# A vision-transformer layer on one core: probabilities turned in two half-height products per block, and the first application of the second attention on four quadrants of the array

## The chip, the cores and the metric

The kernel runs on one core of one Trainium2 chip. The metric is the device time of one execution in microseconds (us); the times given are medians of several runs. TensorE does the matrix products, VectorE (DVE), ScalarE (ACT) and GpSimd (POOL) do the rest, and SyncE (SP) issues most transfers.

## The reference

Sixteen images of 3 x 128 x 128 become 64 tokens of 192 numbers each. Two attention blocks with 12 heads follow, a GELU layer between them, and a quantised linear layer at the end:

```
t = patches(x) @ w_patch + b_patch
q, k, v = split(layernorm(t) @ w_qkv)                     # 12 heads of 64
t = concat(softmax(q k^T / 8) v) @ w_out + b_out + t
t = gelu(layernorm(t) @ w_ff1 + b_ff1) @ w_ff2 + b_ff2 + t
# second attention, 12 heads of 16, heads mixed before and after the softmax
a = softmax(mix(q2 k2^T, W_l) + b_l);  a = mix(a, W_w) + b_w
a = a + lamb * (3 (a - I) a + a);      out = a v2
h = t + concat(out) @ W_proj + b_proj
h = h + int8_linear(round(layernorm(h) / 0.02)) 
```

## The kernel before

The tokens are cut into 8 tiles of 128 tokens, which is two images (i = 0, 1) of 64 tokens each. Each tile passes through some twenty stages, and the stages of up to four tiles are interleaved. Every engine works through one queue whose order is written out by hand, stage call by stage call, at the end of its block; engines meet only through semaphores. TensorE's queue holds filler products (`keep_warm`) in its first and last part.

Three stages turn a matrix of probabilities so that the key index lies on the partitions. `flip_probs` (first attention) turns `p1`, one transposition of 128 x 128 per pair of heads, six in a tile, into the two PSUM banks of `a2_psum`, three to a bank. `flip_mprobs` turns `p2` in eight transpositions of 128 x 96, and `flip_mixed` turns `a_f` in six of 128 x 128, both into `b2_psum`. After each of them ACT copies bank 0 to SBUF and DVE copies bank 1 (`pt_copy`, `r_copy`, `at_copy`), and each copy waits for a semaphore of its own bank. Each transposition is one instruction of TensorE with its weight load; a product of 32-bit numbers is two instructions with two loads.

`attend` and `scores` are 24 products on 64 x 64 parts, and they go round all four quadrants of the array. `apply_once` is also 24 products of 64 x 64 parts with 16 moving columns, but head `hd` always reads rows `hd` and writes rows `hd`, so it uses two quadrants, and all results are in bank 0. `z_blocks` on DVE adds `v_part` to these results (two operations of 64 x 192) and writes `zd`, for which `apply_twice` waits.

In PE's queue `flip_probs` of tile t+2 and `flip_mprobs` of tile t stand close together, mostly behind `patch`, and each waits for the result of POOL's `softmax1` and `softmax2`, which POOL computes one behind the other. `mix2` follows `flip_mprobs` by way of `r_copy`; `flip_mixed` follows `mix2` by way of ACT's `a_copy`; `apply_once` follows `flip_mixed` by way of `at_copy`. ACT's `pt_copy` of tile 0 stands behind `weight_hi(5)`, which waits for the many small transfers counted by `back_loaded`.

Of the kernel before, what the change touches and what calls it, by code (L numbers as in the profile page):

```python
# [75 lines left out]
def vit_layer(nc, x, w_patch, w_qkv, w_out, w_ff1, w_ff2, mw_qkv, mw_proj, f_weight, w_l, b_l, w_w, b_w,  # L76
              row_vectors, lam, channel_vectors, b_ff1, out):
    with ExitStack() as ctx:
# [6 lines left out]
        def hi_lo(name, shape):  # L85
# [47 lines left out]
        pt_f = sb("pt_f", [P, PAIRS, P])  # L133
# [21 lines left out]
        r_f = sb("r_f", [HALF + 1, 2, CHUNKS2 // 2, P])  # L155
        a_f = sb("a_f", [P, HEADS, CHUNKS2, MC2])
        at_f = sb("at_f", [P, PAIRS, P])
# [27 lines left out]
                 "shifted_ready exp_ready row_sum_ready row_inv_ready p1_ready o_done out_done t2_ready t2_stats_ready "  # L185
# [5 lines left out]
                 "mrow_inv_ready p2_ready remixed_done a_ready u_done zd_ready "  # L191
# [100 lines left out]
        def _(pool):  # L292
# [106 lines left out]
            norm1(*step_args(2))  # L399
            mixing()  # L400
            carry1(*step_args(2)); norm2(*step_args(1)); v_share(*step_args(0))
            carry3(*step_args(0)); carry2(*step_args(1)); softmax1(*step_args(2))
            softmax2(*step_args(0)); norm3(*step_args(1)); norm1(*step_args(3))
            carry1(*step_args(3)); v_share(*step_args(1)); norm2(*step_args(2))
            carry2(*step_args(2)); norm4(*step_args(0)); carry4(*step_args(0))
            carry3(*step_args(1)); softmax2(*step_args(1)); softmax1(*step_args(3))
            norm3(*step_args(2)); norm1(*step_args(4)); carry1(*step_args(4))
            norm2(*step_args(3)); norm4(*step_args(1)); v_share(*step_args(2))
            carry3(*step_args(2)); carry4(*step_args(1)); carry2(*step_args(3))
            softmax1(*step_args(4)); softmax2(*step_args(2)); norm3(*step_args(3))  # L410
            norm1(*step_args(5)); carry1(*step_args(5)); norm2(*step_args(4))
            v_share(*step_args(3)); carry3(*step_args(3)); carry2(*step_args(4))
            norm4(*step_args(2)); carry4(*step_args(2)); softmax1(*step_args(5))
            softmax2(*step_args(3)); norm3(*step_args(4)); norm1(*step_args(6))
            carry1(*step_args(6)); norm2(*step_args(5)); carry2(*step_args(5))
            v_share(*step_args(4)); carry3(*step_args(4)); norm4(*step_args(3))
            carry4(*step_args(3)); softmax1(*step_args(6)); softmax2(*step_args(4))
            norm3(*step_args(5)); norm1(*step_args(7)); carry1(*step_args(7))
            norm2(*step_args(6)); v_share(*step_args(5)); carry3(*step_args(5))
            norm4(*step_args(4)); softmax1(*step_args(7)); carry4(*step_args(4))  # L420
            carry2(*step_args(6)); softmax2(*step_args(5)); norm3(*step_args(6))
            norm2(*step_args(7)); v_share(*step_args(6)); norm4(*step_args(5))
            carry3(*step_args(6)); carry2(*step_args(7)); carry4(*step_args(5))
            softmax2(*step_args(6)); norm3(*step_args(7)); norm4(*step_args(6))
            v_share(*step_args(7)); carry3(*step_args(7)); carry4(*step_args(6))
            softmax2(*step_args(7)); norm4(*step_args(7)); carry4(*step_args(7))

        @block.scalar
        def _(act):
# [39 lines left out]
            def pt_copy(t, done, prev):  # L469
                hi_part(S["pt_done"][0], three(bank(a2_psum, 0, HB * P)), S["o_done"], S["pt_ready"][0], pt_f[:, 0:HB, :], done, prev)  # L470
# [55 lines left out]
            def r_copy(t, done, prev):  # L526
                hi_part(S["r_done"][0], bank(b2_psum, 0, BANK)[0:HALF], S["remixed_done"], S["r_ready"][0],
                        flat(r_f[0:HALF, 0, :, :]), done, prev)

            def a_copy(t, done, prev):  # L530

                act.wait_ge(S["remixed_done"], done)
                freed(act, S["at_done"][1], prev)
                nc.scalar.activation(a_f[:, :, :, :].rearrange("p h c m -> p c h m"), remixed.rearrange("p c (h m) -> p c h m", m=MC2), ACT.Copy).then_inc(S["a_ready"], 1)

            def at_copy(t, done, prev):
                hi_part(S["at_done"][0], three(bank(b2_psum, 0, HB * P)), S["c_done"], S["at_ready"][0], at_f[:, 0:HB, :], done, prev)
# [14 lines left out]
            weight_hi(3, wo_hi[:, :, :], wo_f[:, :, :])  # L552
            act.wait_ge(vectors_loaded, 16 * 4)
            weight_hi(4, w1_hi[:, :, :], w1_f[:, :, :])
            exp1(*first)
            v_copy(*first)
# [9 lines left out]
            exp1(*step_args(2)); exp_table(*step_args(1)); v_copy(*step_args(2))  # L566
# [808 lines left out]
```

## Time and profile before

| | us |
|---|---|
| median of 3 runs | 271.91 (271.87 to 272.53) |
| the profiled execution's own time | 272.22 |
| its span, first to last instruction | 270.4 |
| PE busy | 250.4 (93%) |
| DVE busy | 180.8 (67%) |
| ACT busy | 139.0 (51%) |
| POOL busy | 76.5 (28%) |
| mean granted clock of TensorE | 0.994 of full speed |

Busy time is the time in which at least one instruction of the engine runs. PE's instructions overlap each other, so what one of them costs is not its duration but the distance between the starts of neighbours; for a run of n equal instructions that is (duration of the run - duration of one) / (n - 1). The last column of a group of lines is idle time ahead of it and what ended it.

### The profile page before, as it was taken

To read this page: it belongs to the slowest core of one execution; us is meant where nothing else is said; L and a number is where in the kernel's file an instruction comes from. 1 tells how busy PE (TensorE), PEld (TensorE's weight loads), DVE (VectorE), ACT (ScalarE), POOL (GpSimd) and SP (SyncE) were. 2 spreads that over 40 slices of the span, in tenths; PEclk is the share of its full clock that TensorE was granted. 3 is DMA by queue.
4 is the path that set the end of the run, shared out by engine and by line. 5 is a ranking of instruction groups with operands and counts; after the bars stand their busy time and mean duration, and the time that the engine had idled before them with its cause. 6 is when DMAs were issued, how large, how long until landed. Compare 5 with 4: busy or idle time off the path is not lost.

```text
span 270.4 us, 8621 instructions
## 1 busy us (share of the span) xinstructions
PE 250.4 (93%) x3584; PEld 199.5 (74%) x3584; DVE 180.8 (67%) x430; ACT 139.0 (51%) x335; POOL 76.5 (28%) x138
## 2 busy tenths in 40 slices
PE   8889699899999999999999999999998898799887
PEld 5466487796887889968897889787966766675553
DVE  4477368775777787678675876887679757647223
ACT  1473349259374746646496353864468447172110
POOL 1101220623514251126214332154116221403301
PEclk9999899999999999999999999999999999999999
DMA  5993400100100002000200000000000000000000
GB/s 168 390 402 98 116 4 0 61 4 2 36 24 2 4 4 75 4 2 1 74 2 4 0 17 2 4 2 15 4 5 0 17 0 2 18 2 1 15 2 16
DMA packets 5841, 10.82 MB, mean 40 GB/s; under 512 B 1738, under 2 KB 3242, under 8 KB 5802
## 3 DMA queue, kind: packets, MB, share of 16 engines
q1 hardware_dynamic: 5370, 9.78, 10.5%
q8 instruction: 28, 0.46, 0.7%
q10 hardware_dynamic: 432, 0.49, 0.6%
q14 instruction: 11, 0.09, 0.1%
HBM read 9.48 MB, written 0.79 MB: 38 GB/s over the span
## 4 chain that ended last, share of the span: by engine, by line
PE 56%; DVE 13%; SPq 9%; issue 8%; POOL 8%; ACT 5%; DMA 1%; POOLq 0%; DVEq 0%; ACTq 0%
PE b_psum L952 12%; PE a_psum L990 9%; PE a_psum L952 7%; PE b_psum L1130 4%; PE b_psum L990 3%; POOL p L324 3%; PE b_psum L1159 2%; PE b_psum L1135 2%; PE a_psum L957 2%; PE a_psum L1024 2%; SPq L249 2%; PE b_psum L1143 2%; PE a_psum L947 2%; POOL p L350 2%; SPq L271 2%
## 5 line engine op out<-in xcount | busy, mean ns | idle before, releaser
L308 POOL TENSOR_TENSOR ve<-mv,eps_c 128x1 f32<-128x1 f32 x32 | 6.3, 196 | 82.6 <-DVE mv L656 82.5
L324 POOL TENSOR_TENSOR p<-e,row_inv 128x768 f32<-128x768 f32 x8 | 11.8, 1474 | 40.0 <-DVE row_inv L738 40.0
L990 PE MATMUL a_psum<-h1s_hi,wqkv_hi 128*128 128x128 f16 x96 | 21.1, 220 | 0.2
L990 PE MATMUL a_psum<-h1s_rest,wqkv_lo 128*128 128x128 f16 x96 | 21.0, 219 | 0.0
L990 PE MATMUL a_psum<-h1s_lo,wqkv_hi 128*128 128x128 f16 x96 | 21.0, 219 | 0.0
L990 PE MATMUL a_psum<-h1s_rest,wqkv_hi 128*128 128x128 f16 x96 | 21.0, 219 | 0.0
L990 PE MATMUL a_psum<-h1s_hi,wqkv_lo 128*128 128x128 f16 x96 | 21.0, 219 | 0.0
L952 PE MATMUL a_psum<-w_f,gl 128*128 128x192 f32 x96 | 17.4, 331 | 2.4 <-ACT gl L485 2.4
L310 POOL TENSOR_TENSOR rs<-ve,minus_half_c 128x1 f32<-128x1 f32 x32 | 17.7, 554 | 2.5
L952 PEld LDWEIGHTS a_psum<-w_f,gl 128*128 128x128 f32 x96 | 15.4, 190 | 3.6 <-ACT gl L485 2.7
L315 POOL TENSOR_TENSOR t_b<-t,rows_b 128x192 f32<-128x192 f32 x16 | 9.5, 593 | 29.1 <-DVE t L679 29.1
L957 PE MATMUL b_psum<-warm_in 128*128 128x384 f16 x80 | 16.6, 357 | 1.1 <-DVE warm_in L613 1.1
L952 PE MATMUL a_psum<-wp_f,x_f 128*128 128x192 f32 x96 | 17.2, 329 | 0.1
L485 ACT ACTIVATE gl<-a_psum,b_c 128x128 f32<-128x128 f32 x48 | 13.5, 368 | 6.3 <-PE a_psum L990 6.3
L952 PE MATMUL b_psum<-mix_f,r_f 97*128 97x96 f32 x128 | 16.0, 278 | 0.6 <-DVE r_f L668 0.5
L952 PEld LDWEIGHTS a_psum<-wp_f,x_f 128*128 128x128 f32 x96 | 15.6, 190 | 1.0 <-issue 1.0
L952 PEld LDWEIGHTS b_psum<-mix_f,r_f 97*128 97x128 f32 x128 | 14.9, 191 | 1.7 <-ACT r_f L450 0.6
L439 ACT ACTIVATE h<-a_psum,channels_c 128x128 f32<-128x128 f32 (+1 forms) x32 | 12.8, 457 | 5.6 <-PE a_psum L980 5.4
L957 PE MATMUL a_psum<-warm_in 128*128 128x384 f16 x80 | 15.2, 326 | 0.0
L512 ACT ACTIVATE mkw_rest<-b_psum,wl_c 128x128 f32<-128x128 f32 x48 | 13.2, 381 | 2.6 <-PE b_psum L1112 2.6
L450 ACT ACTIVATE pt_f<-a_psum 128x384 f32<-128x384 f32 x8 | 3.9, 489 | 20.4 <-PE a_psum L1044 20.4
L952 PEld LDWEIGHTS b_psum<-v_react,at_f 64*64 64x64 f32 x384 | 12.0, 135 | 2.2 <-issue 2.2
(188 smaller groups left out, 788.5 us busy)
## 6 DMA issues: line engine op xcount, KB each, us to landing
x_f<-in_x SPq DMA_DIRECT2D x7, 384.0 KB, 3.5
wqkv_f<-in_w_qkv SPq DMA_DIRECT2D x3, 768.0 KB, 9.3
w_f<-in_w_ff SPq DMA_DIRECT2D x1, 768.0 KB, 10.3
out_h<-res SPq DMA_DIRECT2D x8, 96.0 KB, 1.6
mw_f<-in_mw_qkv SPq DMA_DIRECT2D x1, 704.0 KB
wp_f<-in_w_patch SPq DMA_DIRECT2D x2, 288.0 KB, 4.2
wo_f<-in_w_out SPq DMA_DIRECT2D x1, 576.0 KB, 9.0
w_f<-in_w_ff SPq DMA_DIRECT2D x1, 576.0 KB, 11.3
```

Source lines behind the costliest of these rows:

```text
L249: sp.dma_start(dst, src).then_inc(LOADED[n][0], 16)
L308: nc.gpsimd.tensor_tensor(ve[:, :], mv[:, 1:2], eps_c[:, :], ALU.add).then_inc(ve_ready, 1)
L310: nc.gpsimd.tensor_tensor(rs[:, :], ve[:, :], minus_half_c[:, :], ALU.pow).then_inc(rs_ready, 1)
L315: nc.gpsimd.tensor_tensor(dst[:, :], src[:, :], bias[:, :], ALU.add).then_inc(dst_ready, 1)
L324: nc.gpsimd.tensor_tensor(p1[:, :, :].rearrange("p (a b) m -> p b a m", b=2), e1_banks, inv.to_broadcast([P, 2, PAIRS, TOKENS]), ALU.mult) ...
L439: last = nc.scalar.activation(hh[0:rows, block, :], ps[0:rows, block * P:(block + 1) * P], ACT.Identity, bias=shift[0:rows, block:block + ...
L485: last = nc.scalar.activation(gl[:, HB * j + a, :], bank(a2_psum, j, HB * P)[:, P * a:P * (a + 1)], ACT.Gelu, bias=b1_c[:, HB * j + a:HB * ...
L512: nc.scalar.activation(mkw_rest[:, g, :], b1_psum[:, 1, 0:P], ACT.Identity, scale=wl_c[:, HEADS + g:HEADS + g + 1])
L952: return nc.tensor.matmul(dst, a, b, start=first, stop=last)
L957: nc.tensor.matmul(bank(psum, 0, 2 * DIM), warm_in[:, 0:P], warm_in[:, :], start=True, stop=True)
L990: last = nc.tensor.matmul(ps, left, right, start=(n == 0), stop=(n == len(steps) - 1))
L1130: nc.tensor.matmul(mixed[toks, b, :, :], mq_f[:, 0, toks], mkw[:, b * H6:(b + 1) * H6, toks], start=False, stop=False)
```

## The change

Every transposition of the three flips becomes two: one for the 64 rows (tokens) of each image, with a 64 x 64 part of the identity, and image i writes bank i. One semaphore stands for the whole flip, so both copies begin after its last product. The arrays in SBUF are laid out by image. In `apply_once` head `hd` of image `i` now writes rows `(hd + i) % 2` of bank `hd`, which goes round all four quadrants, and `z_blocks` becomes four operations of 64 x 96. The orders of all four queues are written anew, with the same stages in them; most stages move by one or two places.

```diff
 # gpsimd: both waits for the flips' semaphores
-                freed(pool, S["pt_done"][1], prev)
+                freed(pool, S["pt_done"], prev)
...
 # scalar (ACT); DVE's three copies change in the same way
             def pt_copy(t, done, prev):
-                hi_part(S["pt_done"][0], three(bank(a2_psum, 0, HB * P)), S["o_done"], S["pt_ready"][0], pt_f[:, 0:HB, :], done, prev)
+                hi_part(S["pt_done"], bank(a2_psum, 0, HB * P), S["o_done"], S["pt_ready"][0], flat(pt_f[:, 0, :, :]), done, prev)
...
             def r_copy(t, done, prev):
-                hi_part(S["r_done"][0], bank(b2_psum, 0, BANK)[0:HALF], S["remixed_done"], S["r_ready"][0],
-                        flat(r_f[0:HALF, 0, :, :]), done, prev)
+                hi_part(S["r_done"], by_chunk(bank(b2_psum, 0, BANK)[0:HALF]), S["remixed_done"], S["r_ready"][0],
+                        r_f[0:HALF, :, 0:TOKENS], done, prev)
...
 # vector (DVE), z_blocks; other_rows(hd, i) is the 64 rows at (hd + i) % 2 * 64
                 for hd in range(2):
                     rows = slice(hd * TOKENS, (hd + 1) * TOKENS)
-                    last = nc.vector.tensor_tensor(zd[rows, :, :, hd * D2:(hd + 1) * D2].rearrange("p i a d -> p (i a) d"),
-                                                   b2_psum[rows, 0, 0:DIM].rearrange("p (k d) -> p k d", d=D2),
-                                                   v_part[rows, t % 2].rearrange("p i a d -> p (i a) d"), ALU.add)
+                    for i in range(TILE_IMAGES):
+                        last = nc.vector.tensor_tensor(zd[rows, i, :, hd * D2:(hd + 1) * D2],
+                                                       b2_psum[other_rows(hd, i), hd, i * HALF:(i + 1) * HALF].rearrange("p (a d) -> p a d", d=D2),
+                                                       v_part[rows, t % 2, i], ALU.add)
...
 # tensor (PE)
             def flip_probs(t, done, prev):
...
-                for j in range(2):
-                    for a in range(HB):
-                        pair = HB * j + a
-                        last = nc.tensor.transpose(bank(a2_psum, j, HB * P)[:, a * P:(a + 1) * P],
-                                                   p1[:, 2 * pair:2 * pair + 2, :].rearrange("p h m -> p (h m)"), ident[:, :])
-                    last.then_inc(S["pt_done"][j], 1)
+                for a in range(PAIRS):
+                    for i in range(TILE_IMAGES):
+                        toks = slice(i * TOKENS, (i + 1) * TOKENS)
+                        last = nc.tensor.transpose(a2_psum[:, i, a * TOKENS:(a + 1) * TOKENS],
+                                                   p1[toks, 2 * a:2 * a + 2, :].rearrange("p h m -> p (h m)"), ident[toks, toks])
+                last.then_inc(S["pt_done"], 1)
...
 # flip_mprobs: 8 -> 16 products, flip_mixed: 6 -> 12, in the same way
...
             def apply_once(t, done, prev):
...
                         for hd in range(2):
                             rows, place = slice(hd * TOKENS, (hd + 1) * TOKENS), (i * PAIRS + a) * D2
-                            last = fp32_product(b2_psum[rows, 0, place:place + D2], at_f[rows, a, toks], v_react[rows, t % 2, i, a, :])
+                            last = fp32_product(b2_psum[other_rows(hd, i), hd, place:place + D2], at_f[rows, i, a, :], v_react[rows, t % 2, i, a, :])
...
 # orders, some places: DVE, tile 1
             blocks_lo(5, mw_lo, mw_f, mw_hi)
-            v_copy(*step_args(1))
             dve.wait_ge(back_loaded, 16 * BACK_LOADS)
             split_bias()
+            v_copy(*step_args(1)); softmax1(*step_args(1)); front_sum(*step_args(0))
...
 # ACT: exp1 and v_copy of tile 0 now stand ahead of weight_hi(4)
...
 # PE: five of the early fillers now stand ahead of the first patch
+            early_filler(0); early_filler(1); early_filler(2)
+            early_filler(3); early_filler(4)
             patch(*first)
```

## Rows read from the trace of the kernel before

**Rows 1.** The page, part 1: busy time, share of the span, instructions.
```profile
PE 250.4 (93%) x3584; PEld 199.5 (74%) x3584; DVE 180.8 (67%) x430; ACT 139.0 (51%) x335; POOL 76.5 (28%) x138
```
**Rows 2.** Busy time by stretch: its length, PE, PEld, DVE, ACT, POOL, clock, DMA.
```profile
72.00:205.00 133.00, 130.58 (x2102) 109.26 (x2101) 97.71 (x237) 77.02 (x195) 42.29 (x75) 1.00 0.05 14
205.00:270.40 65.40, 56.01 (x678) 41.00 (x674) 36.06 (x86) 24.70 (x64) 18.12 (x31) 1.00 0.02 8
```
**Rows 3.** Groups of PE and PEld instructions, whole span: busy us, mean ns of one.
```profile
L952 PE MATMUL b_psum<-v_react,at_f 64*64 64x16 f32 x384 | 12.6, 206 | 0.3 <-DVE at_f L668 0.2
L1143 PE MATMUL b_psum<-ident,p 128*96 128x128 f32 x64 | 8.5, 276 | 1.3 <-POOL p L350 0.7 <-DVE res L843 0.5
L952 PE MATMUL a_psum<-pt_f,v_f 64*64 64x64 f32 x384 | 7.9, 230 | 2.5 <-ACT pt_f L450 2.1 <-DVE pt_f L668 0.3
L1044 PE MATMUL a_psum<-ident,p 128*128 128x128 f32 x48 | 6.7, 275 | 0.9 <-POOL p L324 0.6 <-DVE h L679 0.3
...
L952 PE MATMUL b_psum<-at_f,zd 128*32 128x64 f32 x192 | 5.4, 223 | 0.5 <-DVE zd L814 0.4
...
L952 PEld LDWEIGHTS b_psum<-mix_f,r_f 97*128 97x128 f32 x128 | 14.9, 191 | 1.7 <-ACT r_f L450 0.6 <-issue 0.6
L1044 PEld LDWEIGHTS a_psum<-ident,p 128*128 128x128 f32 x48 | 5.3, 140 | 1.7 <-POOL p L324 1.2 <-issue 0.5
L980 PEld LDWEIGHTS a_psum<-ident,xn 128*64 128x64 f32 x16 | 1.9, 117 | 0.1
```
**Rows 4.** PE's timeline, 100 to 110 us: start, us, engine, line, ..., count.
```profile
100.25 0.82 PE L1044 MATMUL a_psum<-ident,p 128*128 128x128 f32 x6
...
101.52 1.05 PE L1143 MATMUL b_psum<-ident,p 128*96 128x128 f32 x8
102.50 0.93 PE L952 MATMUL a_psum<-pt_f,v_f 64*64 64x64 f32 x48
...
109.58 1.57 PE L952 MATMUL b_psum<-v_react,at_f 64*64 64x16 f32 x48
```
**Rows 5.** PE's timeline, at 117 us.
```profile
117.21 0.34 PE L1126 MATMUL b_psum<-bias_rows,ones_rows 2*128 2x384 f16 x2
```
**Rows 6.** Timeline of PE and POOL, 127 to 131 us.
```profile
127.41 1.52 POOL L350 TENSOR_TENSOR p<-e,mrow_inv 128x768 f32<-128x768 f32 x1
...
127.98 0.82 PE L1044 MATMUL a_psum<-ident,p 128*128 128x128 f32 x6
...
128.98 1.08 PE L1143 MATMUL b_psum<-ident,p 128*96 128x128 f32 x8 [0.19 <-POOL p L350]
```
**Rows 7.** DVE's timeline, 107 to 110 us.
```profile
107.15 1.49 DVE L782 TENSOR_TENSOR mkw<-b_psum,wl_c 128x1280 f32<-128x1280 f32 x1
...
108.89 0.55 DVE L668 COPY at_f<-b_psum 128x384 f32<-128x384 f32 x1
```
**Rows 8.** Groups of DVE instructions, whole span: busy us, mean ns of one.
```profile
L814 DVE TENSOR_TENSOR zd<-b_psum,v_part 64x192 f32<-64x192 f32 x16 | 5.7, 353 | 5.0 <-PE b_psum L952 4.9
...
L668 DVE COPY pt_f<-a_psum 128x384 f32<-128x384 f32 x8 | 4.4, 552 | 4.6 <-PE a_psum L1044 4.5
```
**Rows 9.** Timeline of the last tile, 252 to 262 us.
```profile
253.21 0.59 ACT L450 ACTIVATE r_f<-b_psum 96x512 f32<-96x512 f32 x1 [5.48 <-PE b_psum L1143]
253.64 0.69 DVE L668 COPY r_f<-b_psum 96x512 f32<-96x512 f32 x1 [1.36 <-PE b_psum L1143]
254.47 2.00 PE L952 MATMUL b_psum<-mix_f,r_f 97*128 97x96 f32 x16 [0.22 <-DVE r_f L668]
...
258.99 1.57 PE L952 MATMUL b_psum<-v_react,at_f 64*64 64x16 f32 x48
...
260.60 0.72 DVE L814 TENSOR_TENSOR zd<-b_psum,v_part 64x192 f32<-64x192 f32 x2 [1.76 <-PE b_psum L952]
261.38 0.68 PE L952 MATMUL b_psum<-at_f,zd 128*32 128x64 f32 x24 [0.39 <-DVE zd L814]
```
**Rows 10.** Timeline of the start, 29 to 52 us.
```profile
29.57 1.38 ACT L432 ACTIVATE mw_hi<-mw_f 128x1408 f16<-128x1408 f32 x1 [5.39 <-DMA mix_in<-in_b_w]
...
31.42 1.37 PE L952 MATMUL a_psum<-pt_f,v_f 64*64 64x64 f32 x48 [2.12 <-ACT pt_f L450]
...
51.12 0.56 DVE L668 COPY pt_f<-a_psum 128x384 f32<-128x384 f32 x1
```

More of the change, by code:

```diff
@@ L1058, in attend @@
                                 rows, down = slice(hd * TOKENS, (hd + 1) * TOKENS), (hd + a) % 2 * DH
-                                last = fp32_product(a2_psum[down:down + DH, hd, place], v_f1[rows, i, a, :], pt_f[rows, a, toks])
+                                last = fp32_product(a2_psum[down:down + DH, hd, place], v_f1[rows, i, a, :], pt_f[rows, i, a, :])
                 last.then_inc(S["o_done"], 1)
@@ L1253, in _ @@
-            flip_probs(*step_args(2)); flip_mprobs(*step_args(0)); tr3(*step_args(1))
-            attend(*step_args(2)); mqkv(*step_args(1)); mix2(*step_args(0))
-            project_out(*step_args(2)); flip_mixed(*step_args(0)); tr1(*step_args(3))
-            mscores(*step_args(1)); apply_once(*step_args(0)); queries(*step_args(3), 0)
-            queries(*step_args(3), 1); tr2(*step_args(2)); apply_twice(*step_args(0))
-            keys(*step_args(3)); mproject(*step_args(0)); scores(*step_args(3))
@@ L1259, in _ @@
-            mlp_up(*step_args(2), 0); mlp_up(*step_args(2), 1); values(*step_args(3))
-            tr4(*step_args(0)); mlp_down(*step_args(2)); patch(*step_args(4))
-            ffn(*step_args(0)); flip_probs(*step_args(3)); tr3(*step_args(2))
-            flip_mprobs(*step_args(1)); attend(*step_args(3)); mix2(*step_args(1))
-            mqkv(*step_args(2)); flip_mixed(*step_args(1)); tr1(*step_args(4))
-            project_out(*step_args(3)); apply_once(*step_args(1)); queries(*step_args(4), 0)
@@ L1277, in _ @@
-            mlp_down(*step_args(4)); patch(*step_args(6)); ffn(*step_args(2))
-            flip_probs(*step_args(5)); flip_mprobs(*step_args(3)); attend(*step_args(5))
-            tr3(*step_args(4)); mix2(*step_args(3)); tr1(*step_args(6))
-            project_out(*step_args(5)); mqkv(*step_args(4)); flip_mixed(*step_args(3))
-            queries(*step_args(6), 0); queries(*step_args(6), 1); keys(*step_args(6))
-            tr2(*step_args(5)); apply_once(*step_args(3)); scores(*step_args(6))
-            apply_twice(*step_args(3)); mscores(*step_args(4)); mproject(*step_args(3))
@@ new lines, in _ @@
+            mlp_down(*step_args(2)); patch(*step_args(4)); ffn(*step_args(0))
+            flip_probs(*step_args(3)); tr3(*step_args(2)); flip_mprobs(*step_args(1))
+            attend(*step_args(3)); mix2(*step_args(1)); mqkv(*step_args(2))
+            tr1(*step_args(4)); flip_mixed(*step_args(1)); project_out(*step_args(3))
+            apply_once(*step_args(1)); queries(*step_args(4), 0); queries(*step_args(4), 1)
+            keys(*step_args(4)); tr2(*step_args(3)); apply_twice(*step_args(1))
@@ new lines, in _ @@
+            tr4(*step_args(3)); patch(*step_args(7)); ffn(*step_args(3))
+            flip_probs(*step_args(6)); flip_mprobs(*step_args(4)); attend(*step_args(6))
+            mix2(*step_args(4)); tr3(*step_args(5)); tr1(*step_args(7))
+            project_out(*step_args(6)); mqkv(*step_args(5)); flip_mixed(*step_args(4))
+            queries(*step_args(7), 0); queries(*step_args(7), 1); keys(*step_args(7))
+            tr2(*step_args(6)); apply_once(*step_args(4)); scores(*step_args(7))
+            mscores(*step_args(5)); apply_twice(*step_args(4)); values(*step_args(7))
```

449 lines of the change are left out of this document (228 added, 221 removed).

## The prediction

> **What bounds the kernel now.** I read the page first. PE is busy 93% of the span and the next engine, DVE, 67% [rows 1]; the reader is to see one engine near its limit and none close behind. Busy time by stretch then shows where this holds. From 72 to 205 us PE is busy 130.6 of 133 us while DVE has 97.7 [rows 2]. This is the dense stage: almost five cycles of 27.7 us (`flip_probs` starts at 100.25 in one and at 127.98 in the next [rows 4, 6]), and nearly every us taken out of PE's work should come off the time, unless an order in another queue keeps PE waiting. From 205 to 270 us only two or three tiles are left, PE's gaps are filled with filler products, and what counts is the chain from stage to stage. Before 72 us the chain is set by loads and set-up work: PE's `attend` of tile 0 starts at 31.42 and had waited 2.12 us for ACT's `pt_copy`, which stood behind `mw_hi`, which had waited 5.39 us for small transfers [rows 10]. Neither moves, so the flip of tile 0 can become as short as it likes.
>
> The groups of PE lines give the durations, and PE's timeline the paces, which are the real prices. Of the flips, 6 transpositions take 0.82 us from 100.25, so their pace is (0.82 - 0.275) / 5 = 0.109 us, and 8 take 1.05 us, a pace of (1.05 - 0.276) / 7 = 0.111 us [rows 3, 4]. `attend`, on four quadrants, has 48 instructions in 0.93 us: (0.93 - 0.230) / 47 = 0.0149. `apply_once`, on two quadrants, has 48 in 1.57 us: (1.57 - 0.206) / 47 = 0.0290 [rows 3, 4]. Each quadrant thus takes an instruction per 0.058 to 0.060 us in both stages, although one moves 64 columns and the other 16: the load of 64 columns of 32-bit weights sets this pace, and quadrants work beside each other.
>
> **The change, part by part, for one tile.**
>
> *apply_once.* Same 48 instructions, same loads, four quadrants in the order in which `attend` takes them, and bank `hd` for rows `hd` as there. Price: `attend`'s pace. Saved: 48 x (0.0290 - 0.0149) = 0.68 us. Bounds: 0 if two quadrants stay the limit, and 0.43 if the narrow products keep the pace of `apply_twice` ((0.68 - 0.223) / 23 = 0.020 us [rows 3, 9]). I take 0.68, because `attend`'s loads have exactly this shape.
>
> *The flips.* 20 transpositions become 40, with half the moving columns. A half moves 64 columns instead of 128, so 0.109 becomes 0.055 us if moving is the limit. Its weight load still has 128 columns. A load in a transposition lasts 117 ns at 64 columns and 140 at 128, which is 0.36 ns per column; the plain 32-bit load of 128 columns lasts 191 [rows 3]. So a load for transposing should occupy a half array no longer than about 0.046 to 0.058 us, and the half costs 0.055 to 0.06 us, like an instruction on one quadrant. Then the question is whether the two halves run beside each other. The trace has no transposition on 64 rows. Its nearest row is the pair of bias products, which lie on different row groups, fill all 128 columns and write different banks: both end within 0.34 us where one lasts 331 ns, so they do run beside each other [rows 5]. The four quadrants show the same for 32-bit loads. So my price is 0.058 / 2 = 0.029 us for a half. `flip_probs`: 12 x 0.029 = 0.35 against 0.66, saves 0.31 us. `flip_mprobs`: 16 x 0.029 = 0.46 against 0.88, saves 0.42. `flip_mixed` saves 0.31 like the first. Bounds of a half: 0.027 (half of a moving time of 0.055) and 0.109 (a half costs what a whole does).
>
> *Switches.* From the start of the last of the 8 transpositions (101.52 + 1.05 - 0.276 = 102.29) to the start of `attend` it is 0.21 us, 0.10 more than the pace [rows 4]: going from the whole array to quadrants costs 0.10 us. The flips used to run in the same shape as their neighbours `patch`, `tr1` and `project_out`; now one such switch is added ahead of `flip_probs` and one behind `flip_mixed`, +0.19 us per tile, and up to two more where `tr3` stands between the two flips. The Trainium skill, TensorEngine Tiling (Array Packing), Key Properties, says that a change of the tiling mode drains TensorE, which speaks against this change; the trace agrees, at the 0.10 us just read. If a switch cost nothing, the sum for PE would be 0.19 us per tile better.
>
> *z_blocks.* 384 columns take DVE 552 ns and 192 take 353 [rows 8], 1.04 ns per column and some 154 ns fixed, so 96 columns take 0.25 us and four of them 1.0 against 0.72 us: +0.3 us between `apply_once` and `apply_twice`. In the dense stage queries and keys of another tile lie between these two on PE and hide it; in the last tile nothing does.
>
> *The copies.* ACT's copy used to start after half of the flip (3 x 0.109 = 0.33 us), now after all of it (0.35): no change. DVE's used to start after all, and starts 0.3 to 0.4 us sooner. The copies have as many columns as before; `r_copy` writes pieces of 64, which I cost at nothing.
>
> *Orders.* Stages move by a place or two. `split_bias` now runs ahead of DVE's `v_copy` of tile 1, which brings that tile's probabilities forward by some 0.4 us, but DVE's `pt_f` at 51.12 stands behind work that waits for `patch` [rows 10], so `attend` of tile 1 gains nothing. The filler products ahead of the first `patch` lie under the wait for a bias vector's transfer. I cost the orders at nothing, with 1.5 us either way for the range: PE's waits in the dense stage add up to 133 - 130.6 = 2.4 us, more cannot be taken out, and as much might come in.
>
> PE's work falls by 0.68 + 0.31 + 0.42 + 0.31 - 0.19 = 1.53 us per tile, 12 us for eight.
>
> **What reaches the end.** In the dense stage (tiles 0 to 4) `flip_probs` starts at 127.98 and `flip_mprobs` only at 128.98, after POOL's second softmax, which follows the first back to back [rows 6]. A shorter `flip_probs` only lengthens that wait; its new switch lies in it too. So it gains 0. `flip_mixed` gains little: `apply_once` behind it starts at 109.58, just after DVE's `at_f` at 108.89 + 0.55, and that stands behind the key blocks of 1.49 us, which are paced by `mqkv` and not by the flip [rows 4, 7]. I count 0, its switch included. `flip_mprobs` gains 0.42, since all behind it moves up, less 0.1 in two of the five cycles. `apply_once` gains 0.68. Sum: 5 x (0.68 + 0.42) - 0.2 = 5.3 us.
>
> In the last part: for tile 7, `mix2` at 254.47 waited for DVE's `r_f`, which began 0.43 us after ACT's [rows 9], so -0.42; `flip_mixed` by way of DVE's copy -0.31; `apply_once` -0.68; `z_blocks` +0.3: -1.1. For tile 5, whose `apply_once` stands ahead of tile 7's GELU layer: -0.42 - 0.21 - 0.68 + 0.3, and -0.2 for `flip_probs` of tile 7: -1.2. For tile 6, whose later stages lie behind the key blocks of tile 7: -0.4. Sum: 2.7 us. Up to 72 us: 0.
>
> Total -8.0 us. The span goes from 270.4 to 262.4, and the profiled execution's own time from 272.2 to 264.2. That execution is 0.3 above the median of the runs, so the median goes from 271.9 to 263.9; I say 264.0.
>
> **Rivals.**
>
> *Orders swallow half* (chance 0.14). Speaks for it: DVE has 97.7 us of work in the 133 us [rows 2], and its waits for the flips and key blocks lie close ahead of PE's. Against: 1.5 us less per cycle of 27.7 still leaves PE with 26, DVE with 20.5. Half of 8.0 is 4: 268.
>
> *The halves do not run beside each other* (0.11). A half costs 0.058: the flips take 12, 16 and 12 x 0.058 = 0.70, 0.93 and 0.70 us, 0.13 more than before in all, with 0.2 to 0.3 for switches. `apply_once` stays. On the path: 5 x (0.68 - 0.05) + 2 x 0.4, less the switches, some 3 us: 269.
>
> *Slower: a half transposition costs as much as a whole one* (0.08). The place is the weight load of 128 columns, still there twice. 40 x 0.109 = 4.4 us against 2.2, +2.2 per tile, -0.68 for `apply_once`, +0.2 switches: +1.7 per tile, over the six tiles that count +10 us: 282. It decides from a pace s with 40 s + 0.2 = 2.2 + 0.68, s = 0.067 us. Against it: a load for transposing lasts 140 ns, not 191, and paces of 0.109 are explained by moving 128 columns.
>
> *Narrow products have a floor of their own* (0.03). With the 0.020 us of `apply_twice`, `apply_once` saves 0.43: seven times 0.25 less, 265.7. The Trainium skill, TensorE: Matmul & The Clock Gate, Back-to-back issue gap, gives about 25 ns as the least distance of two products; by that `apply_once` would save only some 0.2 us. The trace disagrees at `attend`'s 14.9 ns, and the measurement decides.
>
> **How the numbers follow.** The forecast itself has 0.64, and its own range is 261 to 266.5: upwards 1.5 us for the orders and 1 for longer waits, downwards 3 of the 4 us of PE's saving that I counted as hidden. The range 260 to 271 takes in the rivals at 268, 269 and 265.7 and leaves out 282 and tails, about 0.15. A time within 0.3% of 271.91, about what a measurement of this kernel can tell, is 271.1 to 272.7. Faster: 0.62 of the forecast, 0.12 of the first rival, 0.07 of the second, 0.03 of the last, 0.84, less a little for orders that do harm: 0.83. Same: 0.06. Slower: 0.08 of the third and 0.03 of the rest: 0.11.
>
> **What would show it.** In the changed profile: `apply_once` 0.9 us long instead of 1.57 on its 48; flips with 12, 16 and 12 instructions in about 0.6, 0.7 and 0.6 us from first start to last end, the two of a pair starting close together; 0.1 us more to the next stage behind `flip_mixed`; waits ahead of `flip_mprobs` longer by 0.2 to 0.3 us; four operations of some 250 ns in `z_blocks`; `patch` to `patch` in the dense stage some 26.6 us instead of 27.7. The prediction is wrong if a half's pace is above 0.05 us, if PE's waits between 72 and 200 us grow by more than 3 us, or if the start, up to DVE's `pt_f` of tile 1 at 51.12, moves.

## The result, and the profile after

The changed kernel takes 267.59 us (median of 4 runs, 266.43 to 269.92) against 271.89 us for the kernel before (4 runs, 271.51 to 272.53) in the same job: a ratio of 0.988, 95% interval 0.984 to 0.992. It is faster, by 4.3 us between the medians and by 3.3 us by the ratio; the prediction had 7.9. The time lies inside the range of 260 to 271, but the gain is about half of what was forecast, by the ratio less than half. The profiled execution took 268.67 us over a span of 266.9.

The page first: busy time by engine, then the granted clock of PE in 40 slices (the digit 7 is a slice of lower clock). It answers to [rows 1].

```profile
PE 241.7 (91%) x3744; PEld 188.6 (71%) x3744; DVE 182.6 (68%) x446; ACT 138.6 (52%) x335; POOL 76.4 (29%) x138
...
PEclk9999999999999999999999999999999997999999
```

Busy time by stretch, the dense stage and the last part, as [rows 2] (after the engines: mean granted clock, DMA share, GB/s):

```profile
71.00:201.30 130.30, 124.33 (x2202) 102.19 (x2202) 99.24 (x247) 76.72 (x195) 42.34 (x75) 1.00 0.05 15
201.30:266.90 65.60, 54.42 (x725) 38.17 (x722) 36.41 (x92) 24.74 (x64) 18.07 (x31) 0.97 0.03 8
```

In the dense stage PE now has 130.3 - 124.3 = 6.0 us of idle time, against 2.4 before. The stage became 2.7 us shorter while PE's work in it fell by 6.3 us. More than half of what PE saved there is now waiting. What it waited for, with the total, the number of waits and the longest, from 72 to 202 us, first before:

```profile
PE b_psum L980 <- DVE xn L661: 0.7, 3, 0.3
PE b_psum L1143 <- POOL p L350: 0.7, 3, 0.3
```

then after:

```profile
PE b_psum L1153 <- POOL p L358: 1.7, 4, 0.7
PE b_psum L989 <- DVE xn L669: 0.9, 2, 0.6
PE b_psum L961 <- DVE r_f L676: 0.9, 2, 0.5
PE b_psum L961 <- DVE zd L823: 0.8, 1, 0.8
PE a_psum L989 <- DVE xn L669: 0.4, 1, 0.4
```

Of the 3.6 us more, 1.0 are POOL's `softmax2` ahead of `flip_mprobs`, which the prediction had counted as lost. The others are new: 0.9 for `r_f` ahead of `mix2`, 0.8 for `zd`, 0.6 for `xn` and 0.3 for a copy of ACT.

The groups of the changed instructions, and what PE waited for ahead of them (busy us, mean ns, idle before), as [rows 3, 8]:

```profile
L961 PE MATMUL b_psum<-v_react,at_f 64*64 64x16 f32 x384 | 7.1, 207 | 1.0 <-DVE at_f L676 1.0
L961 PE MATMUL b_psum<-at_f,zd 128*32 128x64 f32 x192 | 5.4, 223 | 3.0 <-DVE zd L823 2.9
L1153 PE MATMUL b_psum<-ident,p 64*96 64x64 f32 x128 | 5.2, 221 | 2.2 <-POOL p L358 2.0 <-DVE res L852 0.2
L1053 PE MATMUL a_psum<-ident,p 64*128 64x64 f32 x96 | 4.7, 231 | 0.3 <-DVE h L687 0.3
...
L1053 PEld LDWEIGHTS a_psum<-ident,p 64*128 64x128 f32 x96 | 3.7, 139 | 2.0 <-issue 1.2 <-POOL p L332 0.8
...
L823 DVE TENSOR_TENSOR zd<-b_psum,v_part 64x96 f32<-64x96 f32 x32 | 8.1, 254 | 3.0 <-PE b_psum L961 2.7
```

PE's timeline of one cycle, which answers to [rows 4]:

```profile
99.25 0.59 PE L1053 MATMUL a_psum<-ident,p 64*128 64x64 f32 x12
100.13 0.41 PE L989 MATMUL b_psum<-ident,xn 128*128 128x128 f32 x2 [0.29 <-DVE xn L669]
100.47 0.65 PE L1153 MATMUL b_psum<-ident,p 64*96 64x64 f32 x16
101.05 0.93 PE L961 MATMUL a_psum<-pt_f,v_f 64*64 64x64 f32 x48
...
108.64 0.89 PE L961 MATMUL b_psum<-v_react,at_f 64*64 64x16 f32 x48
```

The unit prices of the prediction hold. A half transposition has a pace of (0.59 - 0.231) / 11 = 0.033 us in `flip_probs` and (0.65 - 0.221) / 15 = 0.029 in `flip_mprobs` (forecast 0.029), and `apply_once` takes 0.89 instead of 1.57 us, saving the forecast 0.68. Behind `flip_mixed` the next stage starts 0.15 us after the start of the last product, 0.12 above the pace, where the prediction had 0.10 for a switch. So the gain did not fail on TensorE but in waits. Ahead of `apply_twice` PE now waits 2.9 us for `zd`, in tiles 0, 5 and 7; only the first of these lies in the dense stage. Here is tile 0, first DVE, then PE:

```profile
83.91 0.96 DVE L796 TENSOR_REDUCE mrow_max<-b_psum 128x12 f32<-128x768 f32 x1
84.91 0.96 DVE L800 TENSOR_TENSOR e<-b_psum,mrow_max 128x768 f32<-128x768 f32 x1
85.78 1.05 DVE L823 TENSOR_TENSOR zd<-b_psum,v_part 64x96 f32<-64x96 f32 x4
```

```profile
83.23 0.89 PE L961 MATMUL b_psum<-v_react,at_f 64*64 64x16 f32 x48
85.74 0.39 PE L989 MATMUL a_psum<-ident,xn 128*128 128x128 f32 x2
86.89 0.62 PE L961 MATMUL b_psum<-at_f,zd 128*32 128x64 f32 x21 [0.76 <-DVE zd L823]
```

`apply_once` ends at 84.12. `z_blocks` starts only at 85.78, because it stands on DVE behind `shift2` of the next tile (`mrow_max` and `e` here). A faster `apply_once` cannot bring it forward, and its four pieces end 0.3 us later than two would.

The last tile, as [rows 9]: both copies of `r_f` now start together, at 250.71, and `apply_twice` waits for `zd`:

```profile
250.71 0.69 DVE L676 COPY r_f<-b_psum 96x512 f32<-96x512 f32 x1 [0.94 <-PE b_psum L1153]
...
256.72 1.06 DVE L823 TENSOR_TENSOR zd<-b_psum,v_part 64x96 f32<-64x96 f32 x4 [1.09 <-PE b_psum L961]
```

```profile
255.77 0.89 PE L961 MATMUL b_psum<-v_react,at_f 64*64 64x16 f32 x48 [0.32 <-DVE at_f L676]
...
257.84 0.68 PE L961 MATMUL b_psum<-at_f,zd 128*32 128x64 f32 x24 [0.74 <-DVE zd L823]
```

The digit 7 of the clock is a second thing. By stretch, columns as above:

```profile
219.00:221.00 2.00, 0.83 (x30) 0.41 (x23) 1.92 (x6) 1.66 (x5) 0.00 (x0) 1.00 0.00 0
221.20:222.00 0.80, 0.75 (x26) 0.64 (x27) 0.58 (x2) 0.01 (x1) 0.00 (x0) 0.97 0.00 0
222.00:223.50 1.50, 1.50 (x16) 1.50 (x14) 0.00 (x0) 1.48 (x2) 0.00 (x0) 0.50 0.00 0
223.50:225.20 1.70, 1.70 (x10) 1.53 (x9) 0.15 (x1) 1.15 (x5) 0.00 (x0) 0.50 0.00 0
```

From 222 to 225.2 us PE works at half its clock, 1.2 GHz, one microsecond after a stretch in which it had been busy 0.83 of 2.0 us while it waited for `zd` of tile 5. The kernel before has its own such stretch, at 31.7 to 35.1 us. The runs of one kernel sort by their mean granted clock: the changed one takes 266.5 us at 1.00 (2 runs), 268.7 at 0.994 and 269.9 at 0.987 (one run each); the one before takes 270.6 at 1.00 (19 of 35 runs of the next job) and 272.2 at 0.994 (16). From one of these clocks to the next lower it is 1.2 to 2.2 us. Each of the two profiled executions has one such stretch, so the 3.6 us between them are not the clock's. At equal full clock the change is worth 4.1 us, so the clock alone does not explain the missing 3.8. (In the ratios of this text each kernel's most disturbed executions, over 1.5% above its fastest, are left out; medians are over all.)

### The profile page after: what moved, and what is told of

It is laid out like the page before. It is cut to its first block, busy times and chain, and to the rows that moved or that the text cites. A ratio compares the mean times of both kernels' runs of the same rounds, so it can differ in the third digit from the quotient of the medians.

```text
span 266.9 us, 8956 instructions
## 1 busy us (share of the span) xinstructions
PE 241.7 (91%) x3744; PEld 188.6 (71%) x3744; DVE 182.6 (68%) x446; ACT 138.6 (52%) x335; POOL 76.4 (29%) x138
## 4 chain that ended last, share of the span: by engine, by line
PE 42%; DVE 17%; issue 13%; POOL 10%; SPq 9%; ACT 8%; DMA 1%; POOLq 0%; DVEq 0%; ACTq 0%
PE b_psum L961 9%; PE a_psum L999 8%; PE a_psum L961 6%; PE b_psum L999 3%; POOL p L358 3%; POOL p L332 3%; PE b_psum L1139 3%; SPq L257 2%; PE a_psum L966 2%; DVE mrow_max L796 2%; ACT mkw_rest L520 2%; POOL h_b L323 2%; DVE zd L823 2%; SPq L288 2%; PE b_psum L1144 2%
## 5 line engine op out<-in xcount | busy, mean ns | idle before, releaser
L966 PE MATMUL b_psum<-warm_in 128*128 128x384 f16 x80 | 17.5, 372 | 1.1 <-DVE warm_in L621 1.1
L966 PE MATMUL a_psum<-warm_in 128*128 128x384 f16 x80 | 15.9, 327 | 0.0
L966 PEld LDWEIGHTS b_psum<-warm_in 128*128 128x128 f16 x80 | 8.3, 110 | 7.5 <-issue 3.3
```

Of the source, the lines that this page charges most:

```text
L966: nc.tensor.matmul(bank(psum, 0, 2 * DIM), warm_in[:, 0:P], warm_in[:, :], start=True, stop=True)
```

## The experiments

All times are medians over the runs of one job, beside the kernel before in the same job; intervals are at 95%. "At full clock" is the median of the runs with a granted clock of 1.00. The kernel before took 271.43, 271.89, 271.95 and 271.07 us in the four jobs, and 270.4 to 270.7 at full clock.

**Products or orders.** Four kernels put the parts back one by one. The first has both new products with all orders of before.

> Both new kinds of products, all four queues in the order of the kernel before. Theory W (waits for DVE): PE's work falls by 1.5 us per tile as in the changed kernel, and most of what apply_once gives is lost again in the wait for z_blocks, whatever the order, so the time is near the changed kernel's 267.6, within 1.5 us. Theory O (the new orders do harm): with the old orders the full saving comes through, 264 to 265. Theory O' (the new orders are needed): the old ones leave 269.5 or more.

The second has the three turnings new, `apply_once` and `z_blocks` old, orders of before:

> Only the three flips in halves, apply_once and z_blocks as before, old orders. Forecast of the record for this part: flip_mprobs 0.42 us in the dense stage five times less 0.2, and 1.9 us in the last part: -3.8, so 268.1. Theory W: the gain of flip_mprobs is mostly lost to waits for DVE's xn and r_f in the dense stage, the last part gives its 1.5: 270 to 270.5.

The third has `apply_once` and `z_blocks` new, the turnings old, orders of before:

```diff
-last = fp32_product(b2_psum[rows, 0, place:place + D2], at_f[rows, a, toks], ...)
+last = fp32_product(b2_psum[other_rows(hd, i), hd, place:place + D2], at_f[rows, a, toks], ...)
```

> Only apply_once on four quadrants, with the four operations of z_blocks, flips as before, old orders. Forecast of the record for this part: 5 x 0.68 in the dense stage and 0.8 in the last part: -4.2, so 267.7. Theory W: apply_twice waits for z_blocks, which is no sooner than before, so most of it is lost: -1 to -1.5, 270.5 to 271.

The fourth has old products and new orders:

> The products, copies and z_blocks of the kernel before, in the four new orders. Theory W: orders alone are worth within 1 us, 271 to 272.9. Theory O: 2 us or more slower than before, 274 or more. Theory O': they are faster by themselves, 270.5 or less.

| kernel | median | ratio, interval | at full clock | clocks seen |
|---|---|---|---|---|
| both, old orders | 270.64 | 0.993, 0.990 to 0.997 | none | .994 to .969 |
| turnings, old orders | 273.0 | 0.991, 0.986 to 0.997 | 267.4 | 1.00 x2, .987 x2, .981 x2, .975 x6 |
| `apply_once`, old orders | 272.3 | 1.001, 0.998 to 1.005 | 270.7 | 1.00 x4, .994 x7, .987 |
| neither, new orders | 271.78 | 1.000, 0.996 to 1.004 | 269.8 | 1.00 x2 and lower x10 |

At full clock the turnings are worth 3.2 us, near their forecast of 3.8, the orders 0.8, and `apply_once` with the old orders nothing: 270.7 against 270.6, where the sum has 4.2. Some of these rest on two runs. The kernel with both products and old orders missed its range (266.1 to 269.1) by its median; none of its runs had the full clock, and the four at 0.994 are at 269.0, where the changed kernel's one is at 268.7. The spread is wide. The kernel with the turnings alone reached 0.975 in half its runs, 6 us above its best. Two questions remained: where does `apply_once`'s time go, and what calls the low clock?

**z_blocks.** The first kernel is the changed one with `z_blocks` in two operations, both reading bank 0; half of what `apply_once` writes is left out of the sum.

> The changed kernel with the sum of z_blocks in two operations of 64 x 192 as before, both of which read bank 0; half of what apply_once now leaves in bank 1 is left out of the sum, so the output is not the reference's. It prices the four operations alone. Theory W (the 0.65 us that apply_once saves in the dense stage is lost in apply_twice's wait for zd, which stands on VectorE behind other work): with z_blocks 0.33 us shorter in each tile, apply_twice starts up to 0.33 us earlier in the tiles where it waits, at most 8 x 0.33 = 2.6 us in all, and some 1 to 2 us of it are left at the end: 265 to 265.5 us in an undisturbed run against 266.5. Rival P (the wait is that of the order on VectorE and not of the operations' length; z_blocks begins late): no more than 0.5 us, 266 to 266.5. Both count runs of equal granted clock.

At full clock 265.1 us (2 runs; median of all 268.57, ratio 0.979, 0.975 to 0.984), 1.4 less than the changed kernel. Its row shows that the operations alone changed:

```profile
L822 DVE TENSOR_TENSOR zd<-b_psum,v_part 64x192 f32<-64x192 f32 x16 | 5.6, 353 | 2.8 <-PE b_psum L960 2.7
```

`apply_twice` came nearer to `apply_once` by 0.33 us in tiles 0, 5 and 7, by 0.1 to 0.15 in tiles 1 to 3, and not at all in tiles 4 and 6. In the traces the dense stage, from `flip_mprobs` of tile 0 to that of tile 5, is 0.7 us shorter (136.05 against 136.76). The prediction's "+0.3, hidden in the dense stage" is not hidden in all tiles. The other half of the 1.4 us lies in tiles 5 and 7, where the sum had it.

The second moves `z_blocks` on DVE, and computes everything:

```diff
-at_copy(0); h1_split(3); shift2(1); z_blocks(0); q_copy(3)
+at_copy(0); h1_split(3); z_blocks(0); q_copy(3); shift2(1)
...
-q_copy(4); norm2(3); z_blocks(1)
+z_blocks(1); q_copy(4); norm2(3)
```

> The changed kernel with z_blocks moved ahead on VectorE in two tiles: tile 0's ahead of shift2 of tile 1, tile 1's ahead of q_copy of tile 4 and norm2 of tile 3. Nothing else is changed and nothing is left out. Theory W: apply_twice of tiles 0 and 1 waited 0.8 and 0.3 us for zd, so it starts earlier by 0.5 to 0.8 and 0.3; the end comes 0.5 to 1 us earlier at equal granted clock, 265.5 to 266. Rival: what stood ahead of z_blocks (the shift of the second softmax, the copy of the queries) is then late itself, and scores, mscores or flip_mprobs of the next tile waits as long as was won: no change within 0.3 us, 266.3 to 266.7.

266.2 us at full clock (1 run), 267.49 median (ratio 0.985, 0.981 to 0.988). By time alone this decides nothing: it lies between the two ranges. The traces do. DVE's timeline of tile 0, then PE's:

```profile
85.61 1.06 DVE L823 TENSOR_TENSOR zd<-b_psum,v_part 64x96 f32<-64x96 f32 x4 [0.29 <-PE b_psum L961]
87.37 0.56 DVE L678 TENSOR_SCALAR q_f<-a_psum 128x384 f32<-128x384 f32 x1 [0.70 <-PE a_psum L999]
87.85 0.95 DVE L796 TENSOR_REDUCE mrow_max<-b_psum 128x12 f32<-128x768 f32 x1
```

```profile
84.67 0.89 PE L961 MATMUL b_psum<-v_react,at_f 64*64 64x16 f32 x48
87.17 0.39 PE L989 MATMUL a_psum<-ident,xn 128*128 128x128 f32 x2
87.49 0.68 PE L961 MATMUL b_psum<-at_f,zd 128*32 128x64 f32 x24
```

`z_blocks` now waits for `apply_once` itself, and PE waits for nothing: `apply_twice` follows 2.82 us after `apply_once` started instead of 3.65. That is the whole 0.83 us of tile 0. Then 0.33 us of it goes back in a wait for `k_f`, which DVE copies later; tile 1 gains 0.17, and the dense stage is 0.6 us shorter. So the wait in tile 0 was the order on DVE, and theory W holds with its rival true for two fifths of tile 0's gain.

The third does the same to the kernel that has `apply_once` alone and old orders, in tiles 0, 1 and 2:

> The kernel before with apply_once and z_blocks as changed and the three turnings as before (the run that came out at 270.7 us at full clock, no faster than before), with z_blocks ahead on VectorE in three tiles: tile 0's ahead of shift2 of tile 1, tile 1's and 2's ahead of norm2 of tiles 3 and 4, which waits there 0.93 us for the root from GpSimd. Theory W: the trace without this had a gain of 0.68 us at each apply_once and a loss of 0.57, 1.02 and 1.02 at apply_twice of tiles 0, 1 and 2; z_blocks no longer being late, about 2 us of it come back: 268.3 to 269.3 at full clock. Rival (the four-part product is only worth what PE saves and PE is not what sets the pace there): 270.2 to 270.8.

270.23 us (ratio 0.996, 0.994 to 0.999), at full clock 270.1 against 270.7 without the move and 270.7 for the kernel before in this job: 0.6 us instead of the 2 expected, a miss that ends beside the rival's range. ACT's timeline shows who took tile 0's part, and PE's who waited:

```profile
88.39 0.84 ACT L529 ACTIVATE e<-e 128x768 f32<-128x768 f32 x1 [1.68 <-DVE e L797]
...
90.37 0.36 ACT L455 ACTIVATE c_f<-b_psum 96x256 f32<-96x256 f32 x1
```

```profile
90.88 0.89 PE L958 MATMUL b_psum<-mp_f,c_f 96*128 96x192 f32 x4 [0.99 <-ACT c_f L455]
```

In the old order ACT runs `exp2` of tile 1 ahead of `c_copy` of tile 0. With `shift2` now behind `z_blocks`, `exp2` is late and `c_copy` and `mproject` with it: `apply_twice` started 0.57 us sooner, and from there to `mproject` it took 1.40 us longer. In tiles 3 and 6 `apply_once` stands ahead of a stage that waits anyway (`scores` for `k_f`, `mscores`), and its gain ends there.

**Fillers.** These put products on zeros into the idle places of the changed kernel. The first had a mistake: two fillers ahead of `mlp_down` of tile 6, of which the first must wait until the values of tile 7 are copied.

```diff
+early_filler x3; attend(0) ... +early_filler; project_out(0)
+late_filler(0); late_filler; mlp_down(6)
+late_filler x3; apply_twice(5) ... +late_filler x2; mlp_down(7)
+late_filler; ffn(5) ... +late_filler; apply_once(6) ... +late_filler; apply_twice(7)
```

> The changed kernel with products on zeros (fillers) added in the places where TensorE stood idle for 0.7 to 1.8 us: three ahead of attend of tile 0, one ahead of project_out of tile 0, two ahead of mlp_down of tile 6, three more ahead of apply_twice of tile 5, two ahead of mlp_down of tile 7, one each ahead of ffn of tile 5, apply_once of tile 6 and apply_twice of tile 7. Theory C (each stretch at 1.2 GHz follows idle time of TensorE in the thin parts and costs 1.5 to 2 us, and the changed kernel has more such stretches than the one before): the executions come out at one time, with a granted clock of 1.00, at 266.3 to 267.2, where the changed kernel itself has them at 266.5 to 270. Rival (the stretches come whatever TensorE does): granted clocks of 0.97 to 0.99 and times of 268 to 270 in half the executions as before, and 0.3 to 0.8 us on top for the fillers that come out late.

270.56 us (ratio 0.996), a miss: PE stood 3.03 us at those two fillers, and in the profiled execution the clock fell 1.2 us after the end of that wait. The clocks were 0.994 in ten runs and 1.00 in two. The same with `z_blocks` earlier took 269.89, also outside its range; its five runs at full clock are at 268.3:

> The changed kernel with both edits, the fillers and z_blocks earlier in tiles 0 and 1. If theories W and C hold together: 265.3 to 266.3 in nearly all executions, the fastest of all. If only the clock matters, the same as with the fillers alone. If neither, 268 to 270 in half of them.

Without those two fillers, and with four ahead of `attend` of tile 0:

> The changed kernel with fillers as in the run before, without the two ahead of mlp_down of tile 6 (they had waited for the copy of tile 7's values and cost 2.5 us of their own) and with four ahead of attend of tile 0. Theory C: runs with a granted clock of 1.00 are most of them, and the time is 266.5 to 267.3, where the changed kernel itself spreads over 266.5, 268.7 and 269.9 by its granted clock of 1.00, .994 and .987. Rival (stretches come whatever is filled in): the same spread as without, and 0.3 to 0.6 us on top.

267.36 us (266.56 to 267.73; ratio 0.983, 0.980 to 0.986), with a clock of 1.00 in all 6 runs, as theory C has it. With `z_blocks` earlier as well:

> The same fillers and z_blocks earlier in tiles 0 and 1. The time of the run with the fillers less the 0.67 us that tiles 0 and 1 were seen to gain (0.50 and 0.17 in the trace of the run with z_blocks earlier alone): 265.7 to 266.6 at a granted clock of 1.00. If what was gained there comes back as a wait further on: no more than 0.2 us below the run with the fillers.

265.76 us (265.31 to 266.32; ratio 0.978, 0.975 to 0.981), the fastest kernel here that computes the whole reference. From the start of `attend` of tile 0 to the last `ffn` the trace is 0.7 us shorter than without the move, as expected. More than that cannot be put down to the move: in the traces the rest lies ahead of `attend` of tile 0, where the two kernels are the same, and that start lies anywhere between 30.1 and 31.9 us in the profiled executions of this text. And the turnings alone with old orders, eight fillers in the last part and six at the start:

> The kernel before with the three turnings as changed and apply_once as before (267.4 us at a granted clock of 1.00, 270.7 at .987, 273.4 at .975, where half its executions lay), with fillers in its idle places: five ahead of attend of tile 0, one ahead of project_out of tile 1, nine in the last part. Theory C: granted clock 1.00 or .994 in nearly all executions and a median of 267.4 to 269, that is 4 us below the 273.0 of the same kernel without fillers. Rival: the same spread, median 272 to 274.

268.64 us (ratio 0.989, 0.984 to 0.993), clocks 1.00 x4 and .994 x2, 4.4 us below the 273.0 without. The stretches 26 to 37 us of that kernel without fillers, then of the one with them:

```profile
26.00:30.00 4.00, 2.11 (x21) 1.23 (x19) 1.36 (x5) 0.44 (x1) 2.27 (x4) 1.00 0.58 182
30.00:33.50 3.50, 2.08 (x50) 1.77 (x51) 0.38 (x1) 1.78 (x4) 0.12 (x1) 0.54 0.01 4
33.50:37.00 3.50, 3.40 (x21) 2.79 (x20) 1.60 (x4) 1.72 (x6) 0.00 (x0) 0.50 0.00 0
```

```profile
26.00:30.00 4.00, 3.61 (x32) 2.51 (x31) 1.36 (x5) 0.72 (x1) 2.25 (x4) 1.00 0.57 150
30.00:33.50 3.50, 2.26 (x58) 1.47 (x56) 1.24 (x3) 2.42 (x6) 0.53 (x1) 1.00 0.15 58
```

With PE busy 2.1 of 4 us the clock fell for the next 7 us; with 3.6 of 4 it stayed. So fillers in idle places keep the clock up, and that much of theory C holds. Its other half, that each stretch follows idle time, does not. Here is a later one of the kernel without fillers:

```profile
240.00:242.00 2.00, 1.79 (x33) 1.15 (x32) 0.71 (x2) 1.98 (x5) 0.00 (x0) 0.97 0.04 8
242.00:245.50 3.50, 3.50 (x35) 1.11 (x34) 0.42 (x1) 0.40 (x2) 0.00 (x0) 0.53 0.00 0
```

PE had been busy 1.8 of 2 us. The kernel with fillers has a stretch at the same place, from 240.1 us on, after PE was busy 3.4 of 4 us. What else calls the low clock stays open.

**Two by two.** The last four kernels have the new orders and the fillers of the run at 267.36, so that no clock disturbs them, and differ in the products alone.

> Orders and fillers as in the run with fillers (267.4 us), turnings and apply_once as in the kernel before. The orders alone gave 269.8 us at a granted clock of 1.00, and the fillers hold that clock: 269.8 to 270.8 in nearly all executions. If the prediction's prices were right and only the clock had hidden them, both products are worth 8 us and this comes out at 275.

> The same with apply_once and z_blocks as changed. Theory W (most of what apply_once saves is lost in the wait for zd): 0.3 to 1.5 us below the kernel with neither. By the prediction's sum 4.2 us below it (5 x 0.68 + 1.36 - 0.6).

> The same with the three turnings as changed and apply_once and z_blocks as before. By the prediction's sum (5 x 0.42 - 0.2 and 1.8 in the last part) 3.7 us below the kernel with neither; with the old orders 3.2 us at full clock were measured. 266.5 to 267.5. If the two products share their gain (the same wait swallows both), this is as fast as the kernel with both.

> Both products: the kernel with fillers once more, in one job with the other three. 266.5 to 267.7. If the products add, this lies as far below the turnings alone as apply_once alone lies below neither (0.3 to 1.5 us).

| | old turnings | new turnings |
|---|---|---|
| old `apply_once` | 270.42 | 267.65 |
| new `apply_once` | 269.18 | 266.78 |

All 28 runs had a clock of 1.00, and the intervals of the ratios are 0.6 to 0.7 us to either side. The turnings alone came out just above their range, the other three inside theirs. The kernel before takes 270.4 at full clock in this job, so these orders and fillers are worth nothing in all. The turnings gain 2.8 and 2.4 us, `apply_once` 1.2 and 0.9, of a forecast of 3.8 and 4.2. The traces divide this by stage. Here the dense stage goes from the start of `flip_mprobs` of tile 0 to that of tile 5, and the last part from there to the end. The numbers are us gained; of two, the first is with the other product old and the second with it new:

| | dense stage, forecast | measured | last part, forecast | measured |
|---|---|---|---|---|
| `apply_once` | 3.4 | 0.9, 0.7 | 0.8 | 0.7, 0.7 |
| turnings | 1.9 | 1.3, 1.2 | 1.9 | 1.2, 1.2 |
| orders and fillers | 0 | 0.7 | 0 | -0.7 |

With the old orders `apply_once` is worth -0.2 us in the dense stage, alone (139.54 us to 139.73) and beside the turnings (137.96 to 138.20). So what little it gives there needs the new orders.

Between the starts of `apply_once` and `apply_twice` the traces with the new turnings have, for tiles 0 to 7, in us:

| | 0 | 1 | 2 | 3 | 4 | 5 | 6 | 7 |
|---|---|---|---|---|---|---|---|---|
| old `apply_once` | 3.51 | 5.19 | 3.51 | 2.61 | 4.76 | 2.91 | 4.45 | 2.39 |
| new `apply_once` | 3.65 | 4.93 | 3.42 | 2.18 | 4.44 | 2.74 | 4.31 | 2.06 |

Each of the new ones has 0.68 us less of PE's work. What came in its place in tiles 0 to 4 differs: PE waits 0.76 us for `zd` in tile 0, 0.14 for ACT's `q_f` and 0.04 for `zd` in tile 1, 0.39 in tile 2 for `xn`, which DVE makes behind `z_blocks`, 0.07 for `zd` in tile 3 and 0.29 for ACT's `v_f` in tile 4. Tile 5 in both, DVE and then PE, first with the old `apply_once`:

```profile
217.96 0.96 DVE L796 TENSOR_REDUCE mrow_max<-b_psum 128x12 f32<-128x768 f32 x1 [0.78 <-PE b_psum L1143]
218.95 0.96 DVE L800 TENSOR_TENSOR e<-b_psum,mrow_max 128x768 f32<-128x768 f32 x1
219.82 0.71 DVE L822 TENSOR_TENSOR zd<-b_psum,v_part 64x192 f32<-64x192 f32 x2
```

then with the new one:

```profile
218.47 0.96 DVE L796 TENSOR_REDUCE mrow_max<-b_psum 128x12 f32<-128x768 f32 x1 [0.78 <-PE b_psum L1144]
219.46 0.96 DVE L800 TENSOR_TENSOR e<-b_psum,mrow_max 128x768 f32<-128x768 f32 x1
220.34 1.05 DVE L823 TENSOR_TENSOR zd<-b_psum,v_part 64x96 f32<-64x96 f32 x4
...
221.44 0.68 PE L961 MATMUL b_psum<-at_f,zd 128*32 128x64 f32 x24 [0.45 <-DVE zd L823]
```

The distance from `mrow_max` to `zd` is 1.86 and 1.87 us: `mscores` and `shift2` set it, `apply_once` has no say.

## Why the prediction was wrong in size

**The unit prices were right.** The pace of the halves, `apply_once`'s 0.68, `z_blocks` at 1.05 us: each is within 0.05 us of the forecast for a stage, the halves within 0.004. The Trainium skill (TensorE: Matmul & The Clock Gate, Part 1, on small matmuls) gives about 25 ns as the least distance of two products; here it is (0.89 - 0.207) / 47 = 14.5 ns on four quadrants, and the measurement decides. The Trainium skill (TensorEngine Tiling (Array Packing), Key Properties) has tiles working independently; the halves at 0.029 to 0.033 us agree, where whole transpositions had 0.109.

**The step that failed** is "`apply_once` gains 0.68" in each of the five cycles of the dense stage, with "queries and keys of another tile lie between these two on PE and hide it" of `z_blocks`: 3.4 us in the sum, 0.7 to 0.9 in the traces. What PE does between `apply_once` and `apply_twice` can hide `z_blocks` only if `z_blocks` starts when `apply_once` ends. It starts when DVE comes to it, in tile 0 behind `shift2`, 1.66 us after the end of `apply_once`, in tile 1 behind `q_copy` and `norm2`, 2.93 us after it. Two experiments show parts of what is missing. The four operations take 0.7 us in the dense stage (shown by two operations in their place), and the order on DVE in tiles 0 and 1 takes 0.6 (shown by the move). Both act on the same wait in tile 0, so they may overlap; together they are at most half of the some 2.6 us that are missing. In tiles 3 and 4 `z_blocks` starts within 0.2 us of the end of `apply_once`, so the order ahead of it is not what holds `apply_twice` there. The waits for `xn`, `q_f` and `v_f` listed by tile above are read from the traces and not run. PE's waits in this stage grew by 1.8 us with the new `apply_once`, and its busy time fell by 2.5 and not by 3.4; where the remaining 0.9 is stays open.

**In the last part `apply_once` gave 0.7 of its 0.8.** There `z_blocks` starts within 0.1 us of the end of `apply_once` in tiles 6 and 7.

**The flips in the dense stage** were sized at 5 x 0.42 - 0.2 = 1.9 us and measured 1.2 to 1.3. Comparing the traces with old and new turnings, tiles 0 to 4 gained 0.02, 0.07, 0.32, 0.59 and 0.25 us from `flip_mprobs` to `apply_once`, 1.25 in all. In tile 0 `mix2` follows so late that `flip_mprobs` is off the path. In tile 1 PE now waits 0.51 us ahead of `mix2` for `r_f`, which DVE copies behind another tile's `y_split`.

**The last part** was 2.7 us. Against the kernel with neither product, in the same orders with the same fillers, from `flip_probs` of tile 7 to the last `ffn` it was 2.1: tile 7 gave 1.0 of 1.1, tile 6 0.5 of 0.4, and tile 5 0.6 of 1.2. Tile 5's `apply_once` gave 0.17 of its 0.68, because `z_blocks` follows `shift2` there. Against the kernel before it was 1.4, since the new orders and fillers cost 0.7 us in this part.

**The orders** at nothing within 1.5 us either way were right in sum: 0.0 to 0.8, with fillers and without. With the old products the trace has them winning 0.7 us in the dense stage and losing 0.2 in the last part (58.02 us against 57.84 for the kernel before), where the fillers take another 0.5. What the term did not have is that `apply_once` gives nothing in the old orders.

**The clock** was in no term. Where a stretch at 1.2 GHz came, it mostly followed idle time of PE. In the changed kernel it adds 1.1 us to the median and in the kernel before 0.7 to 1.3, so it is not why the gain was small; to the turnings alone with the old orders it added 5.6. The Trainium skill (TensorE: Matmul & The Clock Gate, Part 1) says that the lower clock is the default and that activity releases it; the runs with fillers agree, at 1.00 in all 6, and the stretch at 240 us, after PE was busy 3.4 of 4 us, does not fit as simply.

**The rivals.** "Orders swallow half" (268, chance 0.14) has the time that was measured, and of its reasons one: DVE's waits lie close ahead of PE's. DVE's `r_f`, `zd` and `xn` make 2.3 of the 3.6 us by which PE's waits grew in the dense stage. It was weighed by DVE's load (20.5 us of 26 per cycle), and load says nothing of the order in which a queue comes to its work. The halves did run beside each other, and there is no floor at 0.020 us. Of the prediction's own signs one worked: PE's waits between 72 and 200 us grew by 3.6 us, past its limit of 3. The other, that DVE's `pt_f` of tile 1 moves, came true as well (51.12 to 50.06) and says nothing: the kernel before had its stretch at the lower clock there, from 31.7 us, and the profiled execution of the changed kernel had not.

## What to carry to other kernels

When an engine's stage becomes shorter, follow its consumer's queue and not its load: find what stands ahead of the consumer and what that waits for; if it is an earlier stage, the saving ends there. Then count what the consumer itself pays for the new layout. And compare kernels at equal granted clock: the turnings alone were 3.2 us faster at full clock and slower by median (273.0 against 271.4), until fillers in PE's idle places brought them to 268.6.

## What the hardware showed that was not expected

Transpositions on 64 rows with 128 columns of identity (weight load 139 ns) run at 0.033 us each when the row groups alternate, so two halves take 0.066 us where a whole one takes 0.109. The clock fell after PE was busy 2.1 of 4 us in one place and 3.4 of 4 in another, and mean granted clocks of whole runs came in steps of about 0.006, with 0.7 to 2.3 us between the times of neighbouring steps.
